# Pairwise field products of a recommendation tower: 48 of the 124 products with the batch on partitions instead of 28, the sums along their rows shared between ScalarE and GpSimd

### What is the reference?

```python
e = jnp.stack([tbl_f[ids[:, f]] for f in range(32)], axis=1)        # 512 x 32 x 64
p, q = e[:, ROW], e[:, COL]                                         # the 496 pairs
kp = jnp.einsum('bpj,ipj->bpi', p, kernel)
z = jnp.sum(kp * q, axis=-1)                                        # 512 x 496
h = jnp.concatenate([z, dense_ctx], axis=1)                         # 512 x 512
h = jnp.maximum(h @ W_top1 + b_top1, 0.0)
h = jnp.maximum(h @ W_top2 + b_top2, 0.0)                           # 512 x 256
y = h @ W_top3
```

### What was edited?

Two more groups of earlier stages are handled in the wide form, (8, 9) from stage 11 and (10, 11) from stage 14, and the group (6, 7) begins at stage 9 instead of 12. So 48 of the 124 products are wide instead of 28, and 76 are blocks or diagonals instead of 96, with 152 tiles to sum on TensorE instead of 192. GpSimd sums the rows of 17 wide products ("g") by five halvings and a last add, ScalarE those of the other 31 ("s"). Each kind has buffers of its own: eight for blocks, three for "s", four for "g". The order of each stage is written out, and ScalarE's row sums are placed by quarters of a product. Fewer stages share the ring of gather buffers. The third chunk of 128 inputs to the first layer holds sums of both forms and is added up on VectorE; the fourth is turned after the first three chunks' part of the first layer, no longer ahead of it.

```diff
-PROD_BUFS = 10
-FIELDS_AHEAD = 3
...
-WIDE_GROUPS = ((4, 6), (6, 12))
...
+WIDE_GROUPS = ((4, 6), (6, 9), (8, 11), (10, 14))
 WIDE_K = (4, 5, 6, 7)
+WIDE_LATE_K = (8, 9, 10, 11)
...
+PLAN = ("f", "fb", "fbb", "bfdbb", "bfbbb", "bbfbbb", "bbsfbbs", "bbdssfbbb", "bsbbbsfbb", "sbbsbsfbsb", "gsbbsfbbbbs",
+        "bsgbgsgbdfsbb", "bbgbssbbsbsfg", "gbsbbgsgsfbbbb", "bsbsbbbssggsfbg", "bgdbbbbbbsgsggss")
...
+QUARTERS_BEFORE = (0, 0, 0, 0, 0, 0, 0, 1, 9, 21, 29, 38, 55, 71, 82, 101)
+CHUNKS_AFTER = ((9, 26), (14, 95))
+SHARED_AFTER = 109
+PIECES_BEFORE = (88, 88, 88, 96, 96, 104)
+BUFS = {"b": 8, "s": 3, "g": 4}
...
-K_ORDER = (0, 1, 3, 2)
...
+LAST = 3
+LAST_PAIRS = P - DENSE
+SHARED = 2
+SHARED_PAIRS = WIDE_PAIRS - LAST_PAIRS
+K_ORDER = (0, 1, SHARED, LAST)
...
+SHARED_TURN_BEHIND = 4
...
+    for l, plan in enumerate(PLAN):
...
+        for kind in plan:
+            if kind == "b":
+                order.append(("block", l, next(blocks)))
+            elif kind == "d":
+                order.append(("diagonal", l))
+            elif kind == "f":
+                order.append(("fields", l + 1))
+            else:
+                order.append(("wide", l, *next(wides), kind))
...
+def wide_place(l, g, c, p):
+    at = 8 * WIDES.index((l, g)) + 4 * c + p
+    if at >= SHARED_PAIRS:
+        return LAST, at - SHARED_PAIRS
+    strip, row = divmod(at, SHARED_PAIRS // STRIPS)
+    return SHARED, 32 * strip + SHARED_ROWS + row
...
+    act_wides, pool_wides = [i for i in wides if order[i][4] == "s"], [i for i in wides if order[i][4] == "g"]
...
+    kinds = {kind: [i for i in products if (order[i][4] if i in wides else "b") == kind] for kind in BUFS}
...
+        bufs = {"b": main[:BUFS["b"]],
+                "s": main[BUFS["b"]:] + [early[:, more_at:more_at + 2 * B]],
+                "g": [k_flat[:, at:at + 2 * B] for at in range(0, 2 * B * BUFS["g"], 2 * B)]}
...
+            pieces_in = [0]
+            for w, i in enumerate(pool_wides):
+                gather_until(PIECES_BEFORE[w] if w < len(PIECES_BEFORE) else 2 * BT * len(gather_stages))
+                _, l, q, g, _ = order[i]
+                if w == 0:
+                    pool.wait_ge(z_shared_cleared, 1)
+                pool.wait_ge(mults_made, mults_by[i])
+                rows = buf_of(i).rearrange("p (n d) -> p n d", d=D)
+                halvings = (32, 16, 8, 4, 2)
+                for n, half in enumerate(halvings):
+                    nc.gpsimd.tensor_tensor(rows[:, :, 0:half], rows[:, :, 0:half], rows[:, :, half:2 * half],
+                                            ALU.add).then_inc(folded, 1)
+                    pool.wait_ge(folded, len(halvings) * (pool_rows_by[i] - 1) + n + 1)
+                ends = buf_of(i).rearrange("p (c j n d) -> p c j n d", c=2, j=2, d=D)
+                for j in (0, 1):
+                    step = wide_place(l, g, 1, 0)[1] - wide_place(l, g, 0, 0)[1]
+                    sums = wide_rows(l, g, 2 * q + j, 0, 0)[:, 0:2 * step].rearrange("p (c n) -> p c n", c=2)[:, :, 0:4]
+                    last = nc.gpsimd.tensor_tensor(sums, ends[:, :, j, :, 0], ends[:, :, j, :, 1], ALU.add)
+                last.then_inc(pool_sums_made, 1)
...
+            def row_sums(quarter):
+                i, c, j = act_wides[quarter // QUARTERS], quarter % QUARTERS // 2, quarter % 2
+                _, l, q, g, _ = order[i]
+                if quarter % QUARTERS == 0:
+                    act.wait_ge(mults_made, mults_by[i])
+                if quarter == 0:
+                    act.wait_ge(z_shared_cleared, 1)
+                rows = buf_of(i).rearrange("p (c j n d) -> p c j n d", c=2, j=2, d=D)
+                for p in range(4):
+                    last = nc.scalar.activation(rows[:, c, j, p, :], rows[:, c, j, p, :], ACT.Copy,
+                                                accum_out=wide_rows(l, g, 2 * q + j, c, p)[:, 0:1])
+                if quarter % QUARTERS == QUARTERS - 1:
+                    last.then_inc(row_sums_made, 1)
...
+            quarters = QUARTERS * len(act_wides)
+            for l in range(STAGES):
+                fields(l)
+                for quarter in range(QUARTERS_BEFORE[l], QUARTERS_BEFORE[l + 1] if l < STAGES - 1 else quarters):
+                    if (l, quarter) in CHUNKS_AFTER:
+                        copy_chunk(CHUNKS_AFTER.index((l, quarter)))
+                    if quarter == SHARED_AFTER:
+                        act.wait_ge(z_shared_turned, 1)
+                        nc.scalar.copy(z_sb[:, SHARED, :], f_ps[:]).then_inc(z_shared_copied, 1)
+                    row_sums(quarter)
+            act.wait_ge(z_rows_turned, 1)
...
+                if n >= BUFS[kind]:
+                    old = kinds[kind][n - BUFS[kind]]
+                    if kind == "b":
+                        dve.wait_ge(sums_made, last_tile[old] // GROUP + 1)
+                    elif kind == "s":
+                        dve.wait_ge(row_sums_made, rows_by[old])
                     else:
-                        dve.wait_ge(sums_made, last_tile[old] // GROUP + 1)
+                        dve.wait_ge(pool_sums_made, pool_rows_by[old])
...
+            dve.wait_ge(sums_made, GROUPS)
+            dve.wait_ge(z_shared_copied, 1)
+            nc.vector.tensor_tensor(z_sb[:, SHARED, :], z_ps[:], z_sb[:, SHARED, :], ALU.add).then_inc(z_shared_made, 1)
...
+            def turn_shared():
+                pe.wait_ge(row_sums_made, in_shared(act_wides))
+                pe.wait_ge(pool_sums_made, in_shared(pool_wides))
+                pe.wait_ge(e_made, STAGES)
+                for t in range(BT):
+                    last = nc.tensor.transpose(f_ps[:, t * P:(t + 1) * P], z_shared[:, t, :], ident[:])
+                last.then_inc(z_shared_turned, 1)
             def turn_rows():
-                pe.wait_ge(row_sums_made, len(wides))
+                pe.wait_ge(row_sums_made, len(act_wides))
+                pe.wait_ge(pool_sums_made, len(pool_wides))
                 pe.wait_ge(dense_in, 16)
-                pe.wait_ge(e_made, STAGES)
+                pe.wait_ge(z_shared_copied, 1)
                 for t in range(BT):
                     last = nc.tensor.transpose(f_ps[:, t * P:(t + 1) * P], z_rows[:, t, :], ident[:])
                 last.then_inc(z_rows_turned, 1)
@@ -585,17 +719,19 @@
             pe.wait_ge(select_made, 3)
             for i in range(len(order) + LAG):
...
-                    turn_rows()
...
+                if i == order.index(("fields", STAGES - 1)) + SHARED_TURN_BEHIND:
+                    turn_shared()
...
             h1_sums((2, 3), K_ORDER[:2])
             h1_sums((0, 1, 2, 3), K_ORDER[2:3])
+            turn_rows()
             h1_sums((0, 1, 2, 3), K_ORDER[3:])
...
```

More of the change, by code:

```diff
@@ L41 @@
 PSUM_BUFS = 3
-PROD_BUFS = 10
-FIELDS_AHEAD = 3
-WIDE_GROUPS = ((4, 6), (6, 12))
+WIDE_GROUPS = ((4, 6), (6, 9), (8, 11), (10, 14))
 WIDE_K = (4, 5, 6, 7)
+WIDE_LATE_K = (8, 9, 10, 11)
+PLAN = ("f", "fb", "fbb", "bfdbb", "bfbbb", "bbfbbb", "bbsfbbs", "bbdssfbbb", "bsbbbsfbb", "sbbsbsfbsb", "gsbbsfbbbbs",
+        "bsgbgsgbdfsbb", "bbgbssbbsbsfg", "gbsbbgsgsfbbbb", "bsbsbbbssggsfbg", "bgdbbbbbbsgsggss")
+QUARTERS = 4
+QUARTERS_BEFORE = (0, 0, 0, 0, 0, 0, 0, 1, 9, 21, 29, 38, 55, 71, 82, 101)
[3 more added lines that the diff above has]
+BUFS = {"b": 8, "s": 3, "g": 4}
+MAIN_BUFS = 10
 WIDE_COLS = 2 * P
@@ L60 @@
 TILES_CHUNK = 64
-assert TILES == (KC1 - 1) * TILES_CHUNK and WIDE_PAIRS + DENSE == P
+SHARED_TILES = TILES - SHARED * TILES_CHUNK
+SHARED_ROWS = 32 - SHARED_PAIRS // STRIPS
+assert TILES % GROUP == 0 and SHARED_PAIRS % (4 * STRIPS) == 0 and 2 * SHARED_TILES == STRIPS * SHARED_ROWS
 LAG = 3
-WIDE_LAG = 2
 def field_order():
@@ L80, in steps @@
     order = [("fields", 0)]
-    for l in range(STAGES):
+    for l, plan in enumerate(PLAN):
         groups = [g for g, (_, first) in enumerate(WIDE_GROUPS) if l >= first]
[L83 to L90, removed]
+        blocks = iter([k for k in range(l) if all(k // 2 != WIDE_GROUPS[g][0] // 2 for g in groups)])
+        wides = iter([(q, g) for q in (0, 1) for g in groups])
+        for kind in plan:
[7 more added lines that the diff above has]
+                order.append(("wide", l, *next(wides), kind))
+        assert not list(blocks) and not list(wides)
     return order
@@ L101, in z_place @@
     return chunk, 32 * (at % STRIPS) + 2 * (at // STRIPS) + h
-def wide_pair(l, g, c, p):
-    return (WIDES.index((l, g)) * 2 + c) * 4 + p
+def wide_place(l, g, c, p):
[4 more added lines that the diff above has]
+    return SHARED, 32 * strip + SHARED_ROWS + row
 def diagonal(n):
@@ L130, in z_layout @@
             t += 2
-    last = P * (KC1 - 1)
     for l, g in WIDES:
@@ L134, in z_layout @@
             for p in range(4):
-                rows[last + wide_pair(l, g, c, p)] = pair_of(2 * WIDE_GROUPS[g][0] + p, 2 * l + c)[0]
+                chunk, row = wide_place(l, g, c, p)
+                rows[P * chunk + row] = pair_of(2 * WIDE_GROUPS[g][0] + p, 2 * l + c)[0]
```

(132 more changed lines are left out.)

### Where does the old version spend its time?

How to read it: one execution, slowest core, us unless ns; L and a number is a source line. 1 busy time by engine, 2 the same in 40 slices (tenths; PEclk the granted TensorE clock), 3 DMA queues, 4 the chain that set the end, 5 groups by cost and what they waited for, 6 DMA issues and landing times.

```text
span 225.3 us, 4115 instructions
## 1 busy us (share of the span) xinstructions
PE 211.7 (94%) x1272; PEld 91.4 (41%) x1272; DVE 165.1 (73%) x171; ACT 137.9 (61%) x941; POOL 100.3 (45%) x110
## 2 busy tenths in 40 slices
PE   0498899999999999999999999999999999999995
PEld 0145452334435443344334454344344443333473
DVE  1699319777798878978798887998799788940053
ACT  2333522220899996865765499999999869921110
POOL 1777777777777777777777772000000000000000
PEclk9999999999999999999999999999999999999999
DMA  5999999411111111111111110000000000000000
GB/s 168 246 322 389 399 389 360 103 29 25 31 27 29 26 31 25 27 30 27 28 25 31 26 29 15 3 0 0 4 0 0 4 0 0 3 0 0 0 1 0
DMA packets 8957, 16.06 MB, mean 71 GB/s; under 512 B 3066, under 2 KB 3706, under 8 KB 8936
## 3 DMA queue, kind: packets, MB, share of 16 engines
q1 hardware_dynamic: 5334, 12.32, 16.4%
q0 software_dynamic: 3328, 3.41, 7.1%
q10 hardware_dynamic: 274, 0.07, 0.2%
HBM read 15.80 MB, written 0.00 MB: 70 GB/s over the span
## 4 chain that ended last, share of the span: by engine, by line
PE 80%; POOL 10%; DMA 5%; issue 3%; DVE 0%; DVEq 0%
PE slot L523 36%; PE z_ps L554 19%; PE slot L532 11%; POOL kept L322 7%; PE slot L570 6%; POOL gathered L322 4%; PE slot L604 3%; PE f_ps L510 3%; DMA kept<-tbl,ids_sb 2%; DMA ids_sb<-ids 2%; PE slot L539 1%; PE f_ps L581 0%; DVE slot L468 0%; DVE early L470 0%; DVEq L170 0%
## 5 line engine op out<-in xcount | busy, mean ns | idle before, releaser
L447 DVE TENSOR_TENSOR prod<-slot,e_pair 128x1024 f32<-128x1024 f32 x92 | 108.5, 1218 | 26.6 <-PE slot L523 26.5
L357 ACT ACTIVATE prod<-prod 128x64 f32<-128x64 f32 x448 | 107.2, 242 | 23.4 <-DVE prod L442 23.3
L523 PE MATMUL slot<-e_pair,k_sb 64*128 64x512 f32 x368 | 93.2, 615 | 0.0
L357 ACT ACTIVATION_READ_ACCUMULATOR prod<-prod 128x1 f32 x448 | 84.1, 188 | 0.0
L322 POOL DMA_INDIRECT gathered<-tbl,ids_sb x72 | 68.7, 955 | 26.0 <-issue 21.6
L523 PEld LDWEIGHTS slot<-e_pair,k_sb 64*128 64x128 f32 x368 | 31.5, 185 | 44.9 <-DVE prod L447 20.9
L554 PE MATMUL z_ps<-prod,select 128*32 128x512 f32 x384 | 46.2, 598 | 0.0
L442 DVE TENSOR_TENSOR prod<-slot,kept 128x1024 f32<-128x1024 f32 x28 | 34.1, 1217 | 3.3 <-PE slot L532 3.3
L322 POOL DMA_INDIRECT kept<-tbl,ids_sb x32 | 30.8, 964 | 9.8 <-issue 9.8
L532 PE MATMUL slot<-k_sb,e_pair 64*128 64x256 f32 x224 | 29.7, 383 | 0.0
L532 PEld LDWEIGHTS slot<-k_sb,e_pair 64*128 64x128 f32 x224 | 21.0, 186 | 15.6 <-DVE prod L447 6.7
(11 more groups left out here) (32 smaller groups left out, 61.0 us busy)
## 6 DMA issues: line engine op xcount, KB each, us to landing
early<-tbl SPq DMA_DIRECT2D x6, 240.0 KB
gathered<-tbl,ids_sb POOLq DMA_INDIRECT x72, 2.4
early<-w SPq DMA_DIRECT2D x1, 1024.0 KB
k_sb<-k_pairs SPq DMA_DIRECT2D x1, 960.0 KB
k_sb<-k_pairs SPq DMA_DIRECT2D x1, 896.0 KB, 21.8
k_sb<-k_pairs SPq DMA_DIRECT2D x1, 832.0 KB, 20.0
early<-small_ids SPq DMA_DIRECT2D x3, 256.0 KB
k_sb<-k_pairs SPq DMA_DIRECT2D x2, 384.0 KB, 9.1
```

The costliest lines, as they stand in the source:

```text
L357: last = nc.scalar.activation(rows[:, c, j, p, :], rows[:, c, j, p, :], ACT.Copy, accum_out=z_rows[:, 2 * q + j, at:at + 1])
L447: nc.vector.tensor_tensor(to.rearrange("p (f b) -> p f b", f=2), ps[:].rearrange("p (f b) -> p f b", f=2), other, ALU.mult).then_inc(mults ...
L523: last = nc.tensor.matmul(ps[:, f * B:(f + 1) * B], k_sb[rows, n, :], e_pair[rows, l, :], start=True, stop=True)
```

### What were the times without the change?

| | |
|---|---|
| time, median of 3 | 227.45 us (227.22 to 227.62) |
| time of the profiled execution | 227.15 us |
| its span | 225.3 us |
| TensorE matmul busy | 211.7 us, 94% |
| VectorE busy | 165.1 us, 73% |
| ScalarE busy | 137.9 us, 61% |
| GpSimd busy | 100.3 us, 45% |
| TensorE clock granted, mean | 0.998 of full |
| chain that ended last, TensorE's share | 80% |

### What did the forecast say?

The prediction took TensorE to bound the stages: -9.3 us of tile sums, +2.5 for engine waits, +0.5 for late field copies, +1.0 for the turn at the end, -5.3 us in all, 222.1 us; range 219 to 227 us in 8 of 10 cases.

### What happened to the run time?

Faster: a run takes 3.8% less time than it did.

| | before | after |
|---|---|---|
| time, median | 227.33 us (227.16 to 227.62) | 218.82 us (218.56 to 219.06) |
| span of the profiled execution | 225.3 us | 217.3 us |

The change is faster by 8.5 us; the ratio is 0.9623, 95% interval 0.9611 to 0.9635. The forecast was 222 us, with a range from 219: the direction is right, the gain was put too low.

A forecast was written before the change was run, and what follows sets the result against it.

The forecast's parts named there:

- What bounds the stages: Stages: TensorE busy throughout from 100 to 160 us; 40 tile sums removed at 0.231 us take 9.3 us off its chain.
- Waits between two engines of nearly equal load: From stage 9 on, TensorE (101.5 us) and VectorE (99 us) wait for each other at bursts of eight tiles: 2.5 us lost.
- Late field copies: From the seventh stage on, ScalarE's row sums fit but fill it, so field copies come late: 0.5 us lost.
- the turn at the end: At the end, the turn and copy of the last row sums stand in TensorE's way: about 1.0 us lost.
- ScalarE's price: ScalarE's row sums: 0.257 us a row, 4.1 us a product, 128 us for 31 products.
- Seven adds: GpSimd's sums: 3.5 us a product at three times VectorE's time, 60 us for 17, so they fit.
- The way to the slower side: GpSimd's adds take 6 us a product, the last turn waits, about 245 us; chance of any slower result 0.14.

### Why the gain was larger than forecast

**What bounds the stages: right, and it is the cause of the gain.** The forecast was 222 us, 3.2 us above the measured 218.8 us. It said that TensorE sets the pace, that a wide product's form costs it the same as a block's, and that 40 tiles less to sum take 9.3 us off it. With 40 tile sums put back into the changed kernel, with zero weights (and one memset to make them), it took 227.65 us instead of 218.82 us, where the kernel before took 227.18 us. So 8.8 us hang on these sums, 0.22 us a tile, and the rest of the change nets to half a microsecond the other way. TensorE's busy time tells the same: it falls by 9.5 us, from 211.7 to 202.2 us, and the tile sums by 9.6 us, from 46.2 to 36.6 us.

**Waits between two engines of nearly equal load, 2.5 us: this step failed.** It was not read from a row. The forecast saw VectorE at 99 us and TensorE at 101.5 us in the last seven stages and charged them for meeting. In the trace TensorE, which sets the pace there, stood still for 0.2 us of the 107.1 us from the first product of stage 9 to the last product, against 0.01 us of 113.7 us before; VectorE's waits fell from 15.6 to 10.0 us. Short waits can hide in a busy stretch, since the ends of matmuls are modelled. But the forms, which would hold them, kept TensorE busy for 81.8 us of the stretch both before and after, while the tile sums in it went from 30.8 to 23.1 us. So the change added about 0.2 us of waits, not 2.5 us. Such waits are not impossible: with 40 tiles left unsummed in the kernel before, in its old order, the time fell by 7.6 us, and TensorE stood still for 1.2 us in these stages, 0.92 us of it in one wait for VectorE. Which part of the change spares that was not shown.

**Late field copies, 0.5 us, and the turn at the end, 1.0 us: too much.** ScalarE was nearly full (29.3 of 30 us between 100 and 130 us), but VectorE waits for TensorE's slots alone, and no wait of TensorE for the copied fields shows in these stages. ScalarE's price was too high as well: 0.257 us a row counted the field copies in, and a row alone repeats every 0.24 us, 3.84 us a product. At the end the turn had been on the chain before, so only the copy was new, and TensorE stands still for 0.75 us while it is made. The forecast took off 4.0 us in all from 9.3 us; the time fell by 8.5 us, so 0.8 us went. That is about this one stop; a second turn, for the third chunk, which the forecast left out, took another 0.59 us on the chain, and what made up for it is not shown.

**GpSimd: priced about right, in part by luck.** Seven adds were put at 3.5 us a product, three times VectorE's time for one product, and no row stood behind the factor of three. The trace has 3.33 us for five halvings and 0.36 us for the last two adds, 3.7 us. The way to the slower side, 6 us a product and 245 us, did not come. The Trainium skill's GPSIMD Engine Reference (section 3.1, Elementwise) puts a float32 add of two tensors at N = 2,048 at 4,497 ns on GpSimd, about twice VectorE's; by that the first halving, of 512 elements a partition, would be some 1.1 us, an estimate. Here it took 1.27 us, and the halving of 32 elements, 0.07 us by the same estimate, took 0.24 us: both are longer than the estimate, by 0.15 and 0.17 us.

**What the forecast did not see: the other parts of the change add nothing to the gain, but undoing any of three costs more than all of it.** Three were undone, each alone, in the changed kernel.

- Every stage ordered by the old rule: 231.76 us, 12.9 us more. Where wide products for ScalarE stand in a row, their three buffers are full and VectorE goes at ScalarE's pace, 3.82 us a product; it waits 8.5 us for ScalarE, a wait that the changed kernel doesn't have, and TensorE behind it falls to half its clock. ScalarE's row sums stayed placed as for the new order, and how much the order alone makes was not measured apart.
- One ring of ten buffers for all kinds, in place of fifteen in three rings: 238.05 us, 19.2 us more. A product that GpSimd sums late holds up every kind behind it, 11.5 us in one stop and 4.2 us in another. How much the smaller number of buffers and the lower clock behind the stops make was not measured apart.
- The last row sums turned ahead of the layers: 228.9 us, 10.1 us more. ScalarE's last row is done at 201.6 us and TensorE's last form at 191.9 us, so TensorE stands still for 9.78 us.

So the cause of the gain is the tile sums that TensorE no longer makes; the order, the buffers and the place of the last turn let it be kept. The forecast had the place of the last turn as a small cost, gave the order and the buffers no price, and priced none of the three by what happens without it.

### What carries over to other kernels?

Where one engine's work sets the pace, price what is taken off it in full and take off a loss only for a wait that a row shows: a second engine at 90% with waits for the first one in its rows is not yet a second limit (here 0.2 us of new waits came, where 2.5 us had been taken off; with fewer tiles summed in the kernel before it was 1.2 us). Work handed to slower engines needs a release path of its own (buffers by consumer, spacing no closer than the consumer's time per piece, its last results asked for last); to price such parts, follow the trace to when the slow engine's results are there and ask who would wait for them. And count what a description says against the rows: here ScalarE sums 32 products and GpSimd 16, not 31 and 17.

### What did the runs show of the hardware?

A stop of TensorE costs more than its length. With each stage of the changed kernel ordered by the old rule, the granted clock was 0.98 in a stretch of 5 us in which TensorE was busy for 2.71 us, 0.50 (1.2 GHz) in the next, and 0.50 in the one behind it, in which TensorE was busy throughout; with the turn ahead of the layers, the granted clock was 0.50 in the 5 us without a matmul, and the turn behind the 9.78 us stop took 1.12 us instead of 0.60 us. At 0.50 the 16 matmuls of two wide forms took 3.79 us, and 1.89 us at full clock in the changed kernel. The low clock in and behind these stops agrees with the Trainium skill, TensorE: Matmul & The Clock Gate (part 1, The HAM clock gate), which has the low clock as the state to which an idle array falls back and from which activity releases it.
